# Moving one half of an output projection to another stretch of an attention sequence, with its output in another PSUM bank

### What does this kernel compute?

```python
xn = _layernorm(x, ln_g, ln_b)
q = jnp.einsum('bnc,ec->bne', xn, w_q)            # 16 heads of 64
k, v = jnp.split(jnp.einsum('bnc,ec->bne', xn, w_kv), 2, axis=-1)
sim = jnp.einsum('bhid,bjd->bhij', q * (scale * sqs), k * sqs)
attn = softmax(where(causal_mask, max_neg, sim))
out = jnp.einsum('bhij,bjd->bhid', attn, v)       # to (b, n, 1024)
out = jnp.einsum('bne,ce->bnc', out, w_out)       # the output projection
x = x + _layernorm(_layernorm(out, lno_g, lno_b), axis=-1)
```

### What was edited?

The projection's second half (`h` = 0) is issued by TensorE at the end of window 1, not in window 0, and its output goes to `ps_t[:, 512:640]`, not to the ring bank. ScalarE copies it out at the start of window 2. The first transpose of window 2 waits for that copy. The tail follows one window or more later on VectorE and GpSimd, and some of their other operations change places; the last part of the tail of sequence `b - 2` now comes in windows 0 and 1 of `b`.

```diff
--- before.py
+++ after.py
@@ -782,6 +782,8 @@
 
                     def attend(b, slot):
                         for w in range(WINDOWS):
+                            if w == 2 and within(b, 2):
+                                power(rs_x[slot], ve_x, "var_x", b + 2, "pow_x")
                             if exists(b, w + 1):
                                 for nb, nu in pair(b, w + 1):
                                     weigh(nb, nu)
@@ -789,12 +791,10 @@
                                 power(rs_y, ve_y, "var_y", b + 2, "pow_y")
                             if w == 0 and within(b, 3):
                                 gather(b + 3, 1 - slot)
-                            if w == 1 and within(b, 2):
-                                power(rs_x[slot], ve_x, "var_x", b + 2, "pow_x")
-                            if w == 1 and later(b, 1):
+                            if w == 2 and later(b, 1):
                                 power(rs_o, ve_o, "var_o", b - 1, "pow_o")
-                            if w == 2 and later(b, 1):
-                                power(rs_o, ve_o, "var_p", b - 1, "pow_p")
+                            if w == 0 and later(b, 2):
+                                power(rs_o, ve_o, "var_p", b - 2, "pow_p")
                     for w in range(WAVES):
                         pool.wait_ge(q["slots_ready"], w + 1)
                         for j in range(WT):
@@ -816,6 +816,7 @@
                     weigh(0, 0)
                     weigh(0, 1)
                     sequences(attend)(pool)
+                    power(rs_o, ve_o, "var_p", B - 2, "pow_p")
 
                 @block.vector
                 def _(dve):
@@ -975,20 +976,20 @@
                             copy_turned(b, 2 * w + 1)
                             if w == 0 and within(b, 2):
                                 feed_first(b + 2, slot)
-                            if w == 1 and later(b, 1):
+                            if w == 2 and later(b, 1):
                                 tail_first(dve, b - 1, 1 - slot)
                             for nb, nu in following[0:1]:
                                 invert(nb, nu)
                             if w == 0 and later(b, 2):
+                                tail_second(dve, b - 2, slot)
+                            if w == 1 and later(b, 2):
                                 tail_third(dve, b - 2, slot)
+                            if w == 2 and within(b, 2):
+                                normalise(b + 2, slot)
+                            for nb, nu in following[1:2]:
+                                invert(nb, nu)
                             if w == 1 and within(b, 2):
                                 feed_second(b + 2, slot)
-                            if w == 2 and within(b, 2):
-                                normalise(b + 2, slot)
-                            if w == 2 and later(b, 1):
-                                tail_second(dve, b - 1, 1 - slot)
-                            for nb, nu in following[1:2]:
-                                invert(nb, nu)
                     choose(0)
                     place(0)
                     choose(1)
@@ -1009,6 +1010,7 @@
                     invert(0, 0)
                     invert(0, 1)
                     sequences(attend)(dve)
+                    tail_second(dve, B - 2, 0)
                     tail_third(dve, B - 2, 0)
 
                 @block.scalar
@@ -1025,8 +1027,6 @@
 
                     def take_keys(n, slot):
                         act.wait_ge(q["ring_made"], copied(n, 2))
-                        if later(n, 2):
-                            take_projection(n - 2, slot, 0)
                         act.activation(kt[slot][:], ring[:, W:2 * W], ACT.Copy)
                         act.activation(vv[slot][:], ring[:, 0:HALVES * DH], ACT.Copy).then_inc(q["ring_read"], 1)
 
@@ -1057,9 +1057,11 @@
                         act.wait_ge(q["pv_made"], b * UNITS + (2 * w + 2))
                         if w == 0:
                             if later(b, 1):
-                                act.wait_ge(q["proj_made"], b * 2)
+                                act.wait_ge(q["proj_made"], b * 2 - 1)
                             act.activation(ot[:, 1024:1536], ps_o[:], ACT.Copy).then_inc(q["o_read"], 2)
                         else:
+                            if w == 1 and later(b, 1):
+                                act.wait_ge(q["proj_made"], b * 2)
                             for u in (2 * w, 2 * w + 1):
                                 c = at_out(u)
                                 act.activation(ot[:, c:c + (512 if u in FIRST else 256)], bank_out(u), ACT.Copy).then_inc(q["o_read"], 1)
@@ -1068,13 +1070,15 @@
                         act.wait_ge(q["proj_made"], b * 2 + (2 - h))
                         if later(b, 2) and h == 1:
                             act.wait_ge(q["tail_own"], b * TAIL - (TAIL + 4))
-                        c = W if h == 1 else D
-                        act.activation(ob[slot][:, h * D:(h + 1) * D], ring[:, c:c + D], ACT.Copy).then_inc(q["proj_read"], 1)
+                        o = ring[:, W:W + D] if h == 1 else ps_t[:, 512:512 + D]
+                        act.activation(ob[slot][:, h * D:(h + 1) * D], o, ACT.Copy).then_inc(q["proj_read"], 1)
 
                     def window(b, slot, w):
                         other, prep = 1 - slot, within(b, 1)
                         if w > 0:
                             take_out(b, w - 1)
+                            if w == 2 and later(b, 1):
+                                take_projection(b - 1, other, 0)
                         elif later(b, 1):
                             take_out(b - 1, 2)
                         copy_turned(b, 2 * w)
@@ -1097,8 +1101,6 @@
                                 take_queries(b + 1, other, 1)
                             else:
                                 take_queries(b + 1, other, 3)
-                        elif w == 0:
-                            take_projection(b - 1, other, 0)
                         for nb, nu in following[1:2]:
                             exponent(nb, nu)
 
@@ -1214,6 +1216,8 @@
                         elif later(b, 1) or u >= 2:
                             pe.wait_ge(q["t_dve"], b * WINDOWS + u // 2)
                             pe.wait_ge(q["o_read"], b * UNITS + u)
+                        if u == 4 and later(b, 1):
+                            pe.wait_ge(q["proj_read"], b * 2)
                         if u in FIRST:
                             order = [(j, j) for j in range(8)]
                         else:
@@ -1244,7 +1248,7 @@
                     def project(b, h):
 
                         pe.wait_ge(q["o_read"], b * UNITS + UNITS)
-                        o = ring[:, W:W + D] if h == 1 else ring[:, D:W]
+                        o = ring[:, W:W + D] if h == 1 else ps_t[:, 512:512 + D]
                         for p in range(PAIRS):
                             c = p * P if h == 0 else 1024 + p * P
                             last = pe.matmul(o, ot[:, c:c + P], wo[:, p * D:(p + 1) * D], start=(p == 0), stop=(p == PAIRS - 1),
@@ -1269,18 +1273,14 @@
                             queries(b + 1, 2 * w - 2)
                         turn(b, 2 * w + 1)
                         if w == 0:
-                            if later(b, 1):
-                                if prep:
-                                    ring_free(b + 1, 1)
-                                else:
-                                    pe.wait_ge(q["proj_read"], b * 2 - 1)
-                                project(b - 1, 0)
                             if prep:
                                 keys(b + 1)
                         elif prep:
                             queries(b + 1, 2 * w - 1)
                         values(b, slot, 2 * w)
                         values(b, slot, 2 * w + 1)
+                        if w == 1 and later(b, 1):
+                            project(b - 1, 0)
 
                     def attend(b, slot):
                         for w in range(WINDOWS):
@@ -1339,7 +1339,6 @@
                     sequences(attend)(pe)
                     pe.wait_ge(q["proj_read"], B * 2 - 2)
                     project(B - 1, 1)
-                    pe.wait_ge(q["proj_read"], B * 2 - 1)
                     project(B - 1, 0)
 
 
```

### What did one profiled run look like?

One profiled execution on the slowest core, in us unless ns is written; L12 is line 12 of the kernel. 1 busy time (PEld: TensorE's weight loads), 2 busy tenths in 40 slices (PEclk: granted clock), 3 DMA queues, 4 the chain that ended last, 5 costly groups with the idle time before them and its releaser, 6 DMA issues. The chain is left out here.

```text
span 1023.4 us, 19462 instructions
## 1 busy us (share of the span) xinstructions
PE 880.1 (86%) x5848; PEld 707.4 (69%) x5848; DVE 629.9 (62%) x1843; ACT 518.4 (51%) x1650; POOL 376.7 (37%) x710
## 2 busy tenths in 40 slices
PE   3683507989899999999999999999869999999996
PEld 1353406978867777777777777777648888888885
DVE  7797684435456676776666667665466655546533
ACT  2335102333477776777767677777633243332431
POOL 5105156011165666667665665654520000000000
PEclk9895557998999999999999999999879999999999
DMA  9100016665510000000000000000000000000000
GB/s 316 62 1 0 0 36 194 177 180 148 155 47 6 7 6 2 6 5 5 5 5 5 3 3 5 5 1 1 1 1 1 11 1 11 11 10 10 1 11 20
DMA packets 39713, 37.79 MB, mean 37 GB/s; under 512 B 4993, under 2 KB 31457, under 8 KB 39265
## 3 DMA queue, kind: packets, MB, share of 16 engines
q1 hardware_dynamic: 37600, 32.81, 10.7%
q0 software_dynamic: 2048, 4.20, 1.4%
HBM read 26.77 MB, written 10.22 MB: 36 GB/s over the span
## 5 line engine op out<-in xcount | busy, mean ns | idle before, releaser
L780 POOL TENSOR_SCALAR pb<-pb,rec 128x128 f32<-128x128 f32 (+1 forms) x512 | 218.6, 446 | 193.5 <-DVE rec L963 193.4
L1046 ACT ACTIVATE pb<-ps_s,neg 128x128 f32<-128x128 f32 (+1 forms) x512 | 208.8, 450 | 6.7 <-DVE neg L956 6.7
L956 DVE TENSOR_REDUCE neg<-ps_s 128x4 f32<-128x1024 f32 (+1 forms) x96 | 113.2, 1220 | 96.1 <-PE ps_s L1204 74.3
L1192 PE MATMUL ps_s<-kt,qt 64*128 64x128 f32 (+1 forms) x1024 | 107.2, 341 | 21.4 <-ACT pb L1046 19.9
L1046 ACT ACTIVATION_READ_ACCUMULATOR pb<-ps_s,neg 128x1 f32 x512 | 122.0, 238 | 0.0
L1192 PEld LDWEIGHTS ps_s<-kt,qt 64*128 64x128 f32 x1024 | 77.6, 186 | 59.2 <-issue 47.5
L1222 PE MATMUL ps_t<-ident,pb 128*128 128x128 f32 x768 | 104.2, 279 | 4.4 <-ACT ot L1065 2.3
L1222 PEld LDWEIGHTS ps_t<-ident,pb 128*128 128x128 f32 x768 | 85.8, 143 | 22.6 <-issue 10.8
L1397 POOL TENSOR_TENSOR rs_out<-ve_out,neg_half 128x4 f32<-128x4 f32 x8 | 8.1, 1006 | 224.8 <-DVE ve_out L1466 224.8
L1053 ACT ACTIVATE pt<-ps_t 128x1024 f32<-128x1024 f32 x48 | 49.2, 1024 | 81.8 <-PE ps_t L1222 81.8
L968 DVE COPY pt<-ps_t 128x1024 f32<-128x1024 f32 x48 | 58.5, 1218 | 17.0 <-PE ps_t L1222 17.0
(11 more groups left out here) (271 smaller groups left out, 1917.2 us busy)
## 6 DMA issues: line engine op xcount, KB each, us to landing
w1b<-in SPq DMA_DIRECT2D x46, 256.0 KB, 3.0
sorted_x<-zero SPq DMA_DIRECT2D x1, 2944.0 KB, 13.1
xin<-sorted_x SPq DMA_DIRECT2D x46, 64.0 KB, 2.6
sorted_y<-res SPq DMA_DIRECT2D x46, 64.0 KB, 2.7
xs<-in SPq DMA_DIRECT2D x4, 512.0 KB, 5.8
w<-in SPq DMA_DIRECT2D x1, 2048.0 KB, 18.2
w<-in SPq DMA_DIRECT2D x2, 1024.0 KB, 8.1
out<-xs SPq DMA_DIRECT2D x8, 256.0 KB, 2.3
```

The source lines that it names most:

```text
L780: last = pool.tensor_scalar(v, v, rec[u % 2][:, j:j + 1], 1.0, ALU.mult, ALU.mult)
L956: dve.reduce_max(neg[u % 2][:, 0:heads], banks_of(u).rearrange("p (e k) -> p e k", e=heads), AX.X, negate=True).then_inc(q["max_ready"], 1)
L1046: last = act.activation(pb[u % 2][:, c], s[:, c], ACT.Exp, bias=neg[u % 2][:, j:j + 1], accum_out=tot[u % 2][:, j:j + 1])
L1192: pe.matmul(s[:, par * 512 + j * size:par * 512 + (j + 1) * size], qt[slot][m, p * W + rows:p * W + rows + P], kt[slot][m, 0:size], start= ...
```

### What were the times without the change?

| what | us |
|---|---|
| time, median of 3 runs (lowest to highest) | 1025.74 (1022.21 to 1028.58) |
| profiled execution: its time / its span | 1025.15 / 1023.4 |
| TensorE busy over the span | 880.1 (86%) |
| 285 to 725 us (attention), 440 us: TensorE / ScalarE / VectorE / GpSimd busy | 419.75 / 322.13 / 292.07 / 271.60 |
| one sequence, window 0 (569.07 to 580.88), 11.81 us: the same four | 11.58 / 8.14 / 8.48 / 5.33 |
| window 1 (580.88 to 589.25), 8.37 us | 8.37 / 5.95 / 5.33 / 6.49 |
| window 2 (589.25 to 598.63), 9.38 us | 8.26 / 7.48 / 6.31 / 6.86 |
| TensorE's scores waiting for ScalarE's exponentials, 285 to 760 us | 17.7 in 16 waits, longest 1.1 |
| VectorE's statistics of `tail_first` in that sequence (window 1) | 587.74 to 588.81 |

### What was expected?

TensorE was taken to set the pace in attention, so only its idle time could be won. About +3 us over 14 sequences, -0.5 us at the final projection and up to +2 us of tail led to 1028 us, between 1017 and 1037.

### Did it help?

The kernel now needs 1.7% more time.

The changed kernel takes 1042.59 us (1041.33 to 1044.31, 4 runs) against 1024.86 us for the kernel before: ratio 1.0172, 95% interval 1.0135 to 1.0208. It is slower by 1.7%. The profiled execution has a span of 1040.4 us, 17.0 us longer than the 1023.4 of before.

The account below looks back on a forecast made before the run.

Parts of the forecast that it names:

- the expected gain: Window 2's 1.12 us TensorE wait goes; window 1 gains 0.6 us of 1.9, with a new wait of about 1.2.
- the moved projection: Matmuls moved from window 0 to window 1: -0.6 + 1.95 - 1.12 = +0.2 us in each of 14 sequences.
- the end: One tail part moves behind the last window of attention, costing up to +2 us.
- The half microsecond won by the final projection: The final projection no longer waits for a copy: -0.5 us.
- the other orders cost little: Statistics ahead of the reciprocal of window 2's first unit, 1.07 us against 1.0 us of slack: a few tenths of wait at most.
- a slack of 1.0 us: GpSimd's scaling ended at 570.39 us for a TensorE transpose at 571.42, leaving 1.0 us of slack.
- The strongest way to slower: GpSimd's 1.0 us slack before the transpose is short, adding a full 1 us per sequence: 1044 us; slower by over 1%, 0.14.

### Why was the prediction wrong?

The main cause of the 17.7 us (1042.59 against 1024.86) is the tail's order on VectorE and GpSimd, not the moved matmuls. The tail is the normalisation of the projected output. Its last part, `tail_third`, was put ahead of the reciprocal of unit 5 (the second unit of window 2) on VectorE, and the inverse root it waits for was put behind the gather on GpSimd. In eleven sequences VectorE waited 1.20 us for that root, its two scalings took 1.89 us instead of 0.57, the reciprocal came 1.9 us after its exponentials, and TensorE's transpose of unit 5 waited 1.25 us. With the tail's new order alone, and the projection left where it was, the kernel took 1042.13 us; with the same tail and only the root taken ahead of the gather, 1026.66 us, and thirteen sequences took 383.31 us where they had taken 383.15 before the change. That one operation's place is worth 15.5 us there, and 9.5 us with the projection moved (1033.07 against 1042.59).

**Right: where the expected gain went.** The forecast was that the wait of 1.12 us in window 2 goes, that a new one of about 1.2 us forms in window 1 because window 0 loses the work that covered ScalarE's exponentials, and that window 1's scores so come 0.6 us earlier and not 1.9. The trace after has no wait in window 2's scores and one of 1.11 us in window 1. From the input's transposes to the second unit's scores it was 591.95 - 585.44 = 6.51 us; before, it was 580.88 + 1.07 - 574.84 = 7.11 us, the scores' start being estimated from eight matmuls. That is 0.6. The Trainium skill, "Trainium Architecture — The Big Picture", section "Inside one NeuronCore", says that each engine has its own instruction stream and that they run in parallel and meet only at semaphores. The trace agrees: the moved 2 us changed where TensorE stood at a meeting with ScalarE, in one window for the better and in the other for the worse.

**Right in kind, a little small: the moved projection.** +0.2 us per sequence was forecast and 0.32 measured (387.43 against 383.31 us for thirteen sequences, with a tail that holds nobody up). The forecast had no wait of window 1's first transposes for GpSimd; in the kernel with the root ahead of the gather there are ten of about 0.18 us. In the change as it was made this cost hardly shows: 1042.59 against 1042.13 us with the projection left in place. There TensorE reaches the transpose of unit 5 later, and its wait for the late reciprocal is shorter by as much, 1.25 us where it was 1.55 with the projection in place and scalings as slow. In whole kernels with the root first it is 1033.07 against 1026.66 us, 6.4 us. The two traces differ by 6.5 us, of which 4.1 lie in the thirteen sequences and 0.4 right behind them; the other 2 us lie about equally ahead of attention and in the feed-forward stage, where both kernels have the same instructions, and are not explained by the move.

**In size right: the end.** Up to +2 us was forecast for the tail part behind the last window; 1.8 us were measured from the last mark to the feed-forward stage, and 1.4 (758.36 - 693.51 against 63.43) with the new tail, its root in time and the projection in place. What these consist of was not taken apart. The half microsecond won by the final projection does not show on its own.

**The step that failed: "the other orders cost little".** The prediction priced one of the reordered operations on VectorE, the statistics ahead of the reciprocal for the next window 0's first unit (it calls this window 2's first unit), against a slack of 1.0 us, and was right that it costs no wait there. It did not price the other one, `tail_third` ahead of the reciprocal of unit 5, nor look up where the root that it waits for stands in GpSimd's order. The slack there was small: before the change GpSimd's scaling of unit 5 ended at 594.60 us and the transpose began at 594.84. With the root behind the gather a sequence in the middle took 30.9 us, with the root first 29.8; over the thirteen sequences it is 398.85 against 387.43 us, 11.4 us. These are what put the time, 14.6 us above the forecast of 1028, outside its range: with the root first it was 1033.07 us, inside it.

**The strongest way to slower** was that slack of 1.0 us being short, with 1 us more in each sequence: 1044 us, at a chance of 0.14 (1028 and 14 times 1 us are 1042; the prediction doesn't say where the other 2 us come from). The size was near by luck, through another reciprocal: the transpose of the next window 0 did not wait (582.05 us, no idle).

**What the repair by order alone shows.** With the reciprocal simply put ahead of `tail_third`, the kernel took 1060.19 us: VectorE then idled 3.11 us for the exponentials, and its later maxima and copy held TensorE's value matmuls 1.86 us; behind that wait the granted TensorE clock fell to 0.51, its 1.2 GHz level, for about 3.4 us in five of thirteen sequences. VectorE has no room to wait in window 1, neither for a root nor for exponentials, though in the changed kernel it is busy 61% of the span. Its time between the first reciprocal and the second is what `tail_third` can use, and only if its root is already there.

**How the delay divides.** The new tail alone, with the projection in place, gave in one trace both kinds of sequence: 30.0 us where the two scalings took about 1.0 us, and 30.9 us where they took 1.89, with the root equally late (VectorE waited 0.87 and 0.93 us). So of the 1.4 us that such a long sequence lost against 29.5, about 0.5 belong to the late root with scalings of 1.0 us and 0.9 to the slower scalings. In the change as it was made every late sequence was of the slow kind. What stays open is what decides between the two kinds.

### What carries over to other kernels?

When work is moved out of a stretch, ask first what it covered there: a wait that it hid comes back, and here 2 us of moved matmuls bought a wait of 1.12 us for one of 1.11. Of every operation that a change of order puts ahead of another, read two rows: where its own input stands in the queue of the engine that makes it, and how much slack the operation behind it had (here 0.24 us). A late operation can also meet another engine's work that it used to miss, as the scalings did here, at 0.9 us a sequence. And a tail that is off the critical path still blocks an engine's queue while it waits, so its inputs should be ready before its turn comes; then it is nearly free, as the 1026.66 us show.

### What was unexpected of the hardware?

VectorE's two 128x128 scalings (a `tensor_scalar` from SBUF to SBUF, about 0.3 us each) took 1.89 us together when they began at 599.81, 0.04 us after GpSimd had begun four scalings of 128x256 (599.77 to 601.61), and 0.57 us when they ran ahead of them (592.39, with GpSimd's from 593.58). The longest single one took 1.435 us after the change, 0.543 before it and 0.348 with the root first. In the middle of the kernel before, the same pair took 0.88 us beside a GpSimd scaling that had begun 0.2 us earlier (568.32 and 568.52).

The ends fit GpSimd's. In the pair at 599.81 the first scaling ends 0.08 us after GpSimd's third one of 128x256, and the second 0.08 us after its fourth. In the pair at 595.18, of the kernel with the new tail and the projection in place, GpSimd had also begun 0.04 us ahead, but the first scaling took 0.52 us and ended 0.08 us after GpSimd's first; there GpSimd's fourth took 0.63 us instead of 0.47. So the same start gave a hold through three instructions of GpSimd in sixteen sequences of the two traces and through one in six.

The Trainium skill, "SBUF — State Buffer", section "Who interferes with whom", says that VectorE and GpSimd share a pair of ports, that a `tensor_scalar` of VectorE can take it in a two-port mode, and that whichever issues first then has it for the whole instruction while the other blocks. The trace agrees as far as this: ahead of GpSimd's scalings VectorE's lost nothing, and behind them they were held. But one scaling of GpSimd takes 0.47 us, and the longest of VectorE's was held for over 1 us; here the measurement says that the block can outlast one instruction, and that the order of the starts alone does not tell for how long. That the ports are what held it is not shown by these traces.
